# A gated block with fp8 attention and a mixed feed-forward: the prologue in another order

### What is the reference?

```python
def _fp8_quant_dequant(x):
    scale = 448.0 / max(amax(abs(x)), 1e-12)          # one amax over the whole tensor, all batches
    return (clip(x * scale, -448, 448)).astype(float8_e4m3fn).astype(float32) / scale

# x, ctx: (4, 512, 512); U: (8, 512, 64); V: (8, 64, 512); W1: (512, 512); W2: (512, 8)
x = x + tanh(g_xattn[0]) * (einsum('bmk,bkn->bmn', qdq(layernorm(x)), qdq(ctx)) + mask)
y = layernorm(x)
h = relu(einsum('bsd,de->bse', y, W1) + b1)
alpha = softmax(einsum('bse,ek->bsk', h, W2) + b2)
vx = einsum('krd,bsd->bskr', V, y)
x = x + tanh(g_ffn[0]) * einsum('bsk,bskd->bsd', alpha, einsum('kdr,bskr->bskd', U, vx))
```

### Which lines change?

- Loads: W1 comes ahead of ctx; the gates and b2 come as one row that TensorE spreads over the partitions; b1 and W2 are loaded last, and b1 is transposed on TensorE.
- GpSimd: the powers stand between halves of the mask additions, and GpSimd does the four shift and unshift operations of batch 0's ctx. VectorE raises the magnitudes to the least value first (`floor_ctx`).
- The scale of W1 is computed alone, early; those of V and U are computed after the first layer norm. The conversion of V and its low half go behind U's.
- The second layer norm of batch 0 is done in pairs of tiles, and its full-precision y is written by VectorE.
- TensorE runs 14 dummy products ahead of the first attention products, and 14 ahead of the first hidden products.
- The attention products of batch 1 come after the V products of batch 0 instead of before them, and VectorE's additions of their result come after `lo_z`.

```diff
-        a_bank = [bank[4], bank[5], bank[6], bank[0]]
+        a_bank = [[bank[4], bank[5], bank[6], bank[0]], [bank[5], bank[6], bank[0], bank[4]],
+                  [bank[4], bank[5], bank[6], bank[0]], [bank[4], bank[5], bank[6], bank[0]]]
         v_bank = [bank[1], bank[2], bank[3], bank[4]]
         o_bank = [bank[5], bank[6], bank[0], bank[1]]
         vt_bank = [bank[0], bank[1], bank[2], bank[3]]
-        ut_bank = [bank[1], bank[2], bank[3], bank[7]]
+        ut_bank = [bank[1], bank[2], bank[3], bank[5]]
+        max_bank = [bank[4], bank[5]]
+        warm_bank = bank[4]
...
+            sp.dma_start(W1_raw[:, :, :], W1_in.rearrange("(c p) e -> p c e", p=P)).then_inc(w_loaded[0], 16)
...
+            sp.dma_start(b1_rows[:, :], b1_in.rearrange("(c p) -> c p", p=P)).then_inc(small_loaded, 16)
+            sp.dma_start(W2[:, :, :], W2_in.rearrange("(c p) k -> p c k", p=P)).then_inc(small_loaded, 16)
...
-            def add_mask(b):
+                nc.gpsimd.tensor_tensor(root[:, g0:g1], ve[:, g0:g1], minus_half[:, 0:g1 - g0], ALU.pow)\
+                  .then_inc(root_ready, 1)
+
+            def add_mask(b, t0, t1):
                 pool.wait_ge(tmask_ready, b + 1)
                 pool.wait_ge(xn_ready, b + 1)
-                for t in range(T):
+                for t in range(t0, t1):
                     xt = x[:, b * T + t, :]
                     nc.gpsimd.tensor_tensor(xt, xt, tmask[:, b, :], ALU.add).then_inc(mask_added, 1)
 
-            inverse_root(0, 0)
-            inverse_root(1, 1, 2)
-            add_mask(0)
-            inverse_root(2, 3)
-            add_mask(1)
-            add_mask(2)
-            add_mask(3)
-            for b in range(B):
-                inverse_root(3 + b, b)
+            def shift_ctx(h):
+                part = slice(h * HW, (h + 1) * HW)
+                pool.wait_ge(ctx_scaled, h + 1)
+                pool.wait_ge(c_floored, h + 1)
+                nc.gpsimd.tensor_tensor(shifted[:, h, :], magic[:, 1, part], cx[:, 0, part], ALU.add)\
+                  .then_inc(c_shifted, 1)
+
+            def unshift_ctx(h):
+                part = slice(h * HW, (h + 1) * HW)
+                pool.wait_ge(c_shifted, h + 1)
+                nc.gpsimd.tensor_tensor(cq2[:, part], magic[:, 1, part], shifted[:, h, :], ALU.subtract)\
+                  .then_inc(cq_ready, 1)
+
+            inverse_root(0, 0, T)
+            add_mask(0, 0, 2)
+            inverse_root(1, T, 3 * T)
+            add_mask(0, 2, T)
+            add_mask(1, 0, 2)
+            inverse_root(2, 3 * T, 4 * T)
+            add_mask(1, 2, T)
+            add_mask(2, 0, T)
+            add_mask(3, 0, T)
+            pool.wait_ge(mask_spread, B)
+            shift_ctx(0)
+            shift_ctx(1)
+            unshift_ctx(0)
+            unshift_ctx(1)
+            inverse_root(3, 0, 2)
+            inverse_root(4, 2, T)
+            for b in range(1, B):
+                inverse_root(4 + b, T * b, T * (b + 1))
...
             sum_abs(0, W1_raw[:, :, :], W1_hi)
+            act.wait_ge(wscale_ready[0], 1)
+            act.wait_ge(w_summed, 1)
+            nc.scalar.activation(W1_hi[:, :, :], W1_raw[:, :, :], ACT.Copy, scale=wup[:, 0:1]).then_inc(w1_hi_ready, 1)
+            act.wait_ge(qscale_ready[1], 2)
+            scale_half(1, 0, 0)
+            scale_half(1, 0, 1)
             sum_abs(1, V_raw, VT_hi)
-            act.wait_ge(qscale_ready[1], 2)
-            scale_halves(1, 0)
-            sum_abs(2, U_raw, UT_hi)
             act.wait_ge(qscale_ready[0], 2)
             for t in range(T):
                 scale_part(0, 0, slice(t * D, (t + 1) * D))
-            act.wait_ge(wscale_ready, 1)
-            act.wait_ge(w_summed, 3)
-            nc.scalar.activation(W1_hi[:, :, :], W1_raw[:, :, :], ACT.Copy, scale=wup[:, 0:1]).then_inc(w1_hi_ready, 1)
             act.wait_ge(v_turned, C)
+            act.wait_ge(w_summed, 2)
             for c in range(C):
                 nc.scalar.activation(VT32[:, c, :], vt_bank[c][:, :], ACT.Copy).then_inc(vt_out, 1)
-            act.wait_ge(vt_out, C)
-            nc.scalar.activation(VT_hi[:, :, :], VT32, ACT.Copy, scale=wup[:, 1:2]).then_inc(v_hi_ready, 1)
-            for t in range(T):
-                split_y(0, t, 4)
+            act.wait_ge(b1_turned, 1)
+            nc.scalar.activation(b1[:, :], b1_at, ACT.Copy).then_inc(b1_ready, 1)
+            sum_abs(2, U_raw, UT_hi)
+            act.wait_ge(ln_ready, 4)
+            hi_y(0, 0)
+            hi_y(0, 1)
+            act.wait_ge(ln_ready, 5)
+            hi_y(0, 2)
+            hi_y(0, 3)
+            act.wait_ge(wscale_ready[1], 1)
+            act.wait_ge(w_summed, 3)
             for e in range(E):
                 act.wait_ge(u_turned, e + 1)
                 nc.scalar.activation(UT_hi[:, e, :], ut_bank[e][:, :], ACT.Copy, scale=wup[:, 2:3])\
                   .then_inc(u_hi_ready, 1)
-            scale_halves(1, 1)
-            scale_halves(0, 1)
+            act.wait_ge(vt_out, C)
+            nc.scalar.activation(VT_hi[:, :, :], VT32, ACT.Copy, scale=wup[:, 1:2]).then_inc(v_hi_ready, 1)
+            scale_half(1, 1, 0)
+            scale_half(1, 1, 1)
+            act.wait_ge(b1_ready, 1)
...
+            def floor_ctx(h):
+                part = slice(h * HW, (h + 1) * HW)
+                dve.wait_ge(ctx_scaled, h + 1)
+                v.tensor_scalar(magic[:, 1, part], magic[:, 1, part], LEAST16, None, ALU.max).then_inc(c_floored, 1)
...
+            def attn_stats(b, t):
+                dve.wait_ge(x1_ready, T * b + t + 1)
+                stats(T * b + t)
+
+            def whole_y(b, t):
+                dve.wait_ge(ln_ready, 4 + t // 2)
+                g = b * T + t
+                v.tensor_scalar(y32(b, t), x[:, g, :], rstd[:, g:g + 1], nmr[:, g:g + 1], ALU.mult, ALU.add)\
+                 .then_inc(y_ready, 1)
...
             x_max(0)
-            norms(2, 3)
+            norms(2, 3 * T, 4 * T, mv_of_x, newt_of_x)
             ctx_max(0)
-            x_max(1)
             ctx_max(1)
             ctx_max(2)
+            weight_scales(0, 0, 1)
             ctx_max(3)
             all_max(1)
+            x_max(1)
+            scales(1)
             x_max(2)
-            scales(1)
+            floor_ctx(0)
+            floor_ctx(1)
             x_max(3)
             all_max(0)
+            w1_lo(0)
+            scales(0)
+            for t in range(T):
+                shift_x_tile(t)
+                if t:
+                    join(1)
+                    unshift_x_tile(t - 1)
+            join()
+            unshift_x_tile(T - 1)
             dve.wait_ge(gates_ready, 1)
-            dve.wait_ge(ctx_scaled, 1)
-            shift(1, 0, slice(0, HW), shifted[:, 0, :])
-            scales(0)
             link(v.scalar_tensor_tensor(undo_a[:, :], aall[:, 0:1], 1.0 / (FP8_MAX * FP8_MAX), aall[:, 1:2],
                                         ALU.mult, ALU.mult))
-            dve.wait_ge(ctx_scaled, 2)
-            shift(1, 0, slice(HW, W), shifted[:, 1, :])
             join()
             link(v.tensor_tensor(undo_a[:, :], undo_a[:, :], tgates[:, 0:1], ALU.mult))
-            for h in range(2):
-                unshift(1, cq2, slice(h * HW, (h + 1) * HW), shifted[:, h, :], cq_ready)
-            dve.wait_ge(cq_ready, 2)
-            for t in range(T):
-                quantise_x_tile(t)
-            weight_scales()
-            w1_lo(0)
+            join()
+            add_attn(0, 0)
             w1_lo(1)
-            for t in range(T):
-                add_attn(0, t)
-            last_attn_stats(0)
-            spread_stats(0)
+            attn_stats(0, 0)
+            add_attn(0, 1)
+            attn_stats(0, 1)
+            spread_stats(0, 2)
+            add_attn(0, 2)
+            attn_stats(0, 2)
+            norms(3, 0, 2)
+            add_attn(0, 3)
+            attn_stats(0, 3)
+            spread_stats(2, T)
+            whole_y(0, 0)
+            whole_y(0, 1)
+            lo_y(0, 0)
+            norms(4, 2, T)
+            lo_y(0, 1)
+            whole_y(0, 2)
+            whole_y(0, 3)
+            lo_y(0, 2)
+            lo_y(0, 3)
             w1_lo(2)
-            norms(3, 0)
             w1_lo(3)
-            for t in range(T):
-                lo_y(0, t)
+            weight_scales(1, 1, 3)
+            link(v.scalar_tensor_tensor(undo_o[:, :], wdown[:, 1:2], 1.0 / Z_DOWN, wdown[:, 2:3], ALU.mult, ALU.mult))
+            join()
+            link(v.tensor_tensor(undo_o[:, :], undo_o[:, :], tgates[:, 1:2], ALU.mult))
             for e in range(E):
                 u_lo(e)
+            v_lo()
             quantise_ctx(1)
...
+                if b == 0:
+                    for t in range(T):
+                        add_attn(1, t)
+                        if t:
+                            attn_stats(1, t - 1)
+                    attn_stats(1, T - 1)
+                    spread_stats(T, 2 * T)
+                    add_ffn(0, 0)
+                    norms(5, T, 2 * T)
...
```

(208 more changed lines are left out.)

257 lines of the change are left out of this document (98 added, 159 removed).

### Where does the old version spend its time?

The page is one execution under the profiler, slowest core; times in us unless marked ns, Lnnn a source line. Parts: engine busy times, 40 slices in busy tenths (PEclk is TensorE's granted clock), DMA queues, the critical chain, the costliest instruction groups (busy, mean ns, idle before and its releaser), DMA issues.

```text
span 242.0 us, 2350 instructions
## 1 busy us (share of the span) xinstructions
PE 167.8 (69%) x813; PEld 85.7 (35%) x813; DVE 155.9 (64%) x276; ACT 108.6 (45%) x142; POOL 28.7 (12%) x32
## 2 busy tenths in 40 slices
PE   5600001500830099999889999997999998999794
PEld 2100001400220034764334484443475443466341
DVE  2388399999695679685798186799068572003622
ACT  0209838098546994129952207991213900221300
POOL 1103999300002000010000001000001000000000
PEclk9999999965795559999999999999999999999999
DMA  4899993001300801303793300696400689000552
GB/s 136 286 364 386 387 283 72 0 0 23 65 0 15 158 3 24 63 0 63 150 224 108 65 3 3 120 188 213 87 0 0 89 161 272 0 3 1 108 151 87
DMA packets 55757, 26.39 MB, mean 109 GB/s; under 512 B 48577, under 2 KB 48577, under 8 KB 55745
## 3 DMA queue, kind: packets, MB, share of 16 engines
q1 hardware_dynamic: 54256, 26.22, 41.8%
q10 hardware_dynamic: 1490, 0.03, 0.4%
HBM read 11.57 MB, written 4.19 MB: 65 GB/s over the span
## 4 chain that ended last, share of the span: by engine, by line
PE 40%; DVE 21%; DMA 13%; ACT 12%; issue 4%; POOL 4%; SPq 3%; ACTq 1%; DVEq 0%; POOLq 0%
PE bank L746 6%; PE bank L747 6%; DMA W<-in_L_ffn_W 6%; PE bank L748 6%; DMA zT<-zhl 5%; PE bank L719 5%; PE bank L765 4%; DVE amax L435 4%; PE bank L790 3%; PE bank L792 3%; PE bank L791 3%; ACT yhl L320 3%; PE bank L723 3%; DMA yT<-yhl 3%; ACT xn L321 3%
## 5 line engine op out<-in xcount | busy, mean ns | idle before, releaser
L765 PE MATMUL bank<-VT_hi,yT 128*128 128x512 f16 x128 | 39.8, 379 | 0.0
L746 PE MATMUL bank<-yT,W_hi 128*128 128x512 f16 x64 | 25.5, 398 | 18.7 <-DMA yT<-yhl 16.8
L327 ACT ACTIVATE hT<-bank,b,wdown 128x512 f32<-128x512 f32 x16 | 12.4, 778 | 44.3 <-PE bank L748 44.3
L404 DVE BATCH_NORM_STATS2 bn<-x 128x6 f32<-128x512 f32 x32 | 20.7, 683 | 9.7 <-DMA x<-in_x 9.7
L261 POOL TENSOR_TENSOR root<-ve,minus_half 128x4 f32<-128x4 f32 (+1 forms) x7 | 8.2, 1167 | 152.7 <-DVE ve L412 152.7
L790 PE MATMUL bank<-UT_hi,zT 128*128 128x512 f16 x64 | 24.3, 379 | 2.6 <-DMA zT<-zhl 2.5
L719 PE MATMUL bank<-cq,xqT 128*128 128x512 f16 x64 | 21.0, 403 | 6.8 <-DMA xqT<-xq 5.4
L804 PE MATMUL bank<-ident,yT 128*128 128x128 f32 x16 | 3.6, 422 | 31.6 <-ACT VT_hi L301 31.6
L747 PE MATMUL bank<-yT,W_hi 128*128 128x512 f16 x64 | 25.5, 398 | 0.0
L748 PE MATMUL bank<-yT,W_lo 128*128 128x512 f16 x64 | 25.3, 395 | 0.0
L791 PE MATMUL bank<-UT_lo,zT 128*128 128x512 f16 x64 | 24.3, 379 | 0.0
(11 more groups left out here) (84 smaller groups left out, 267.1 us busy)
## 6 DMA issues: line engine op xcount, KB each, us to landing
cx<-in_ctx SPq DMA_DIRECT2D x4, 1024.0 KB, 15.4
out<-x SPq DMA_DIRECT2D x16, 256.0 KB, 2.4
x<-in_x SPq DMA_DIRECT2D x3, 1024.0 KB, 13.6
x<-in_x SPq DMA_DIRECT2D x2, 512.0 KB, 5.1
hT<-in_L_ffn_W SPq DMA_DIRECT2D x1, 1024.0 KB, 16.3
yT<-in_L_ffn_V SPq DMA_DIRECT2D x1, 1024.0 KB, 14.2
zT<-in_L_ffn_U SPq DMA_DIRECT2D x4, 256.0 KB, 8.5
xqT<-xq SPq DMA_TRANSPOSE x16, 2.5
```

The lines of the kernel that those rows point to most:

```text
L404: link(v.bn_stats(bn[:, b, t, :], x[:, b * T + t, :]))
L746: mm(h_bank[e][:, :], W1_hi[:, c, cols], hi[:, c, :], start=(c == 0), stop=False)
L765: last = mm(v_bank[t][:, :], s[:, c, :], m[:, c, :], start=(n == 0), stop=(n == 3 * C - 1))
```

### What were the times without the change?

| | before |
|---|---|
| median of three runs | 242.48 us |
| the profiled execution: its time / its span | 243.87 us / 242.0 us |
| TensorE busy | 167.8 us (69%) |
| VectorE busy | 155.9 us (64%) |
| ScalarE busy | 108.6 us (45%) |
| GpSimd busy | 28.7 us (12%) |
| mean granted TensorE clock | 0.934 |
| share of the chain of waits: PE / VectorE / DMA / ScalarE / GpSimd | 40% / 21% / 13% / 12% / 4% |

### What happened to the run time?

Run time went up by 1.7%.

The kernel after takes 246.88 us (median of four runs, 246.81 to 247.75), the kernel before, timed with it again, 242.88 us. The ratio is 1.0169 with a 95% interval of 1.013 to 1.0207: slower by 4.0 us, and outside the range of 236 to 242.8 us. The profiled execution took 246.93 us, its span is 245.0 us; it is 3.1 us above the profiled execution of before (243.87 us), which was one of that kernel's longer ones, so the profiled pair differs by 1 us less than the medians do.

The account below looks back on a forecast made before the run. Bound until 84.7 us by a chain through VectorE, ScalarE and GpSimd, then by TensorE. Prologue 3 us earlier, nothing won in the first stage, later stages unchanged: near 239.5 us, range 236 to 242.8 us.

Parts of the forecast that it names:

- the prologue 3 us shorter: Before batch 0's hidden products: they were to start near 81.5 us, against 84.7 before.
- a late y: First stage: batch 1's attention comes after the V products, so TensorE, with only 38 us of work, waits some 4 us.
- the stage's length: First stage, between hidden products of batches 0 and 1: as long as before, 42.1 us.
- the sum: Whole kernel: 3 us earlier into the first stage, nothing won in it, a time near 239.5 us.
- the 42.5 us: First stage: batch 1's additions, norm, y and transposes end some 42.5 us after the stage's start.
- its sentence on the other side: VectorE waits for GpSimd's long operations in both quantisations, late y idles TensorE into a slow clock: 244.5 us; slower: 0.13.
- The scale of x: Prologue: ready at 57 us by estimate, against 52.6 before, behind W1's scale, a low half and a wait for ctx.
- GpSimd was done with ctx: Prologue: GpSimd needs about 2.5 us for a half of ctx and works until about 61 us.
- the feared hold-up of the x tiles: Prologue: first x shifts held up beside GpSimd's work; last quantised x tile at 65 us, against 61.9 before.
- from 65 us to 78: Prologue: from the last quantised x tile at 65 us to the last low half near 78, against 81.2 before.
- the savings it names: Prologue after the x tiles: 4.7 us of W1 and weight-scale work gone; paired second norm with shared y saves about 3.
- gave back 3 us: First stage: dummy products keep the clock up; hidden products, 13.4 us at clock 0.78, gain 3 us at full speed.

### Why was the prediction wrong?

The prediction was 239.5 us from two terms: the prologue 3 us shorter, and a first stage (from the first hidden products of batch 0 to those of batch 1) as long as before, 42.1 us, because its gain in clock would be eaten by a late y, the normalised input of the feed-forward. The later stages were to keep their 38.4 us each. Measured were 246.88 us against 242.88 us.

**The main cause of the slowdown is the new order of the first stage.** Batch 1's attention stands behind batch 0's V products, and VectorE's additions of its result behind the last low fp16 half of z (the operand of the U products), so the norm and y of batch 1 come late, and ScalarE scales the next ctx later still. TensorE then stands still for 10.3 us in a stage in which it had waited 2 us in all. With this order alone put into the kernel before, the time rose from 242.64 to 253.15 us, and the same hole of 10.1 us appeared.

**The step that failed: the stage's length.** The prediction saw that the attention was late and put the wait at 4 us, with the transposed y as its end, 42.5 us after the stage's start. The stage took 49.2 us (77.86 to 127.06), and the wait was 10.3 us. (A y at 42.5 us would by itself have made a stage of 42.5 us, not the 42.1 us of the sum.) Two things were missing in it, and a third in the stage behind:

- *The bank behind the y.* The first hidden product of batch 1 writes the bank that holds the third feed-forward tile of batch 0, and VectorE adds that tile only after quantising batch 2's ctx, which waits for ScalarE, which makes y first. By the trace y was ready near 122.7 us and the bank at 126.9, so some 4 us of the hole are the bank's. The chain of before already showed this pair, the ctx quantised at 123.8 to 126.0 us, the addition, and the hidden products at 126.85 us, but with TensorE waiting only 1.0 us for it. With the two additions moved ahead of the quantisation, the wait was 6.2 us and ended with y, and the time fell to 242.52 us.
- *The y itself.* It was ready some 44.8 us into the stage (an estimate: the last low half ended 41.5 us into it, at 119.4 us, and the transposes landed 3.3 us after their issue), not 42.5. From the start of the softmax to that last low half VectorE's chain took 21.1 us: 7.0 for z, 5.6 for batch 1's additions and statistics, 1.9 for the norm, 6.6 for y. The quantised x of batch 1, now scaled by ScalarE behind all four relus, was ready only at 98.4 us, and this cost little: the softmax began 1.5 us after the last logits (96.8 us), and with the order alone in the kernel before, where that x was ready 10 us sooner in the stage, the stage was as long (49.7 us). The prediction gives the 42.5 us as one figure, so which of its parts was too short is not on record.
- *The clock behind the hole.* The granted clock, full when TensorE stopped, was at its lower level (1.2 of 2.4 GHz: products 0.43 us apart instead of 0.22) for the first 12 hidden products of batch 1, and the second stage took 41.05 us instead of 38.4. With 44 dummy products in the hole the products stayed 0.22 us apart and the time fell by 2.05 us, to 244.83 us. The prediction named such a clock only in its sentence on the other side.

**The prologue: right in direction, mis-sized by half.** The hidden products of batch 0 started 6.9 us earlier, not 3. The prediction had read that VectorE's small operations took 1.22 us in place of 0.16 beside GpSimd's additions, and put down no gain for the first norm, where they did. In fact the change had put the means and intermediates of the first norm into PSUM, and these operations took 0.17 us each beside the same additions. Two lines of the change do this (`mv_of_x` and `newt_of_x` are made parts of `bank[7]`); the prediction passed over them, and the diff shown ahead of it leaves them out. They are nearly the whole gain: with these tensors back in SBUF the first hidden products started at 83.87 us in place of 77.86, and the time rose by 6.4 us to 253.29 us.

The Trainium skill, page "SBUF — State Buffer", section "SBUF: two separate sides", says that VectorE and GpSimd share one pair of SBUF ports, that an operation of VectorE with two inputs in SBUF needs it against a GpSimd operation that reads SBUF, and that whichever starts first holds it for its whole instruction while the other blocks. By that rule, one input in PSUM frees VectorE: the traces agree, 0.17 us against 1.2 us beside mask additions of 1.24 us each.

In the rest of the prologue the errors were smaller. The scale of x was ready at 53.2 us, not 57: the last norm ended at 29.5 us instead of 34.4, and the work put ahead of that scale took back 5.5 us (23.7 us from the norm to the scale, against 18.2), 2.6 us of it for one low half of W1 beside GpSimd, where another took 0.74 us alone. With the small tensors back in SBUF the scale came at 59.2 us, so without the gain of the norm the 57 were 2 us too low. GpSimd was done with ctx at 54.5 us, not 61, just ahead of VectorE's first shift of x at 54.6 us, so the feared hold-up of the x tiles did not come. From the last quantised x tile to the last low half of y it took 13.4 us against 19.3 before. The forecast went from 65 us to 78, which is 13, but the savings it names (4.7 and 3 us) make 11.6 of the 19.3, so it agrees with the measured step only by that slip.

**The dummy products ahead of the first hidden products did not hold the clock.** They ended at 71.3 us, 6.6 us before the hidden products, whose first 7 came 0.43 us apart. The forecast gave back 3 us; the hidden products took 12.0 us instead of 13.4. Even this 1.4 us is not shown to be theirs. With the dummies the profiled executions of the kernel after and its variants had 6 to 13 products at the low clock there; without them the kernel before had 14, and the kernel before with the new order of the first stage had 7.

**The sum.** The prologue gave 6.9 us; the first stage took 7.1 us more than before; the low clock in the second stage took 2.7 us more; with 0.1 us behind that, the span of the profiled executions grew by 3.0 us (242.0 to 245.0). The medians, 4.0 us apart, are met from two runs: the order alone cost 10.5 us in the kernel before, and the tensors in PSUM were worth 6.4 us in the kernel after, which leaves a loss of 4.1 us and next to nothing for all the rest of the change. What is open: with the stage's old order put back into the kernel after, three of eight executions took 241.2 to 241.7 us and five 246.8 to 247.9 us. The short ones fit this account; the long ones are as slow as the kernel after, their mean granted clock does not explain them (0.951 to 0.958 in four of the five, 0.950 to 0.957 in the short ones), and none was traced.

### What carries over to other kernels?

When work is moved behind a stage, follow not only its own result but everything that stands behind it in the queues of the engines that handle it: here a PSUM bank came free last, behind ScalarE's and VectorE's work on the next batch's ctx, some 4 us after the y that the prediction had followed. A gain in a prologue is worth only what the next full stage lets through, so price that stage with its new order by itself, from the release of each bank that its successor writes. And where GpSimd works beside VectorE, keep one of VectorE's two tensor operands in PSUM; small tensors fit there, and here that was worth 6.4 us.

### What was not expected of the hardware?

- The place of two small tensors decided over 6.4 us: two-tensor operations of VectorE took 0.17 us with one operand in PSUM, and 1.2 us with both in SBUF beside GpSimd's additions. Operations with at most one tensor in SBUF to read (`tensor_reduce` over 2048 columns, 2.28 us; the small `tensor_scalar` and `reciprocal`, 0.15 us) were not held up beside them. The larger `tensor_scalar` of bf16 magnitudes, which reads one tensor too, took 0.43 us alone and 0.94 us beside a GpSimd operation.
- TensorE's granted clock was at its lower level behind holes of 10.3, 6.6 and 6.2 us, and behind one of 4.6 us too, with the old order put back (five products in 2.0 us); it was full behind one of 1.4 us, at the hidden products of batch 2. How many products ran low did not follow the hole: 12 behind 10.3 us in the kernel after, 7 behind 10.5 us with the small tensors back in SBUF, 11 behind 10.1 us with the order alone, 7 and 13 behind 6.6 and 6.7 us. At 0.21 us each, that moves a start by up to 1.3 us between executions.
